# Zero products on TensorE in a six-phase decoder kernel: at phase entries and ends, ahead of first stacks, and in the first loop

## The chip, the core and the metric

The kernel runs on one core of a Trainium2 chip. The metric is the device time of one execution in microseconds (us); less is better. PE is TensorE's matmul stream, DVE the vector engine, ACT the scalar engine, POOL GpSimd, SP the engine that issues most DMAs. TensorE's clock is granted at one of two levels, 1.2 or 2.4 GHz; the profile shows it as PEclk, 0.50 for the lower level and 1.00 for the upper one, or a mean over a stretch.

## The reference

A decoder of six sublayers on x (16 batches, 100 rows, 256 columns), with a context of 361 rows of 192 columns a batch. Each sublayer's output is added to x and normalised.

```python
x = _layernorm(x + L0_attn(x))          # 16 heads, relative positions
x = _layernorm(x + L0_xattn(x, ctx))    # 8 heads, LN on both inputs
x = _layernorm(x + L0_ffn(x))           # gelu, rank 64 on both sides, 1024 wide
x = _layernorm(x + L1_attn(x))          # 16 heads, alibi bias
x = _layernorm(x + L1_xattn(x, ctx))    # 16 heads, masked context
x = _layernorm(x + L1_ffn(x))           # top 2 of 8 experts and a shared one, silu
```

## The kernel before

Six functions run one after the other, each a block of its own: relative_self (tiles s_..., 0 to 258.3 us), cross (c_..., to 606.2), lowrank_ffn (f_..., to 700.2), alibi_self (s_..., to 910.8), masked_cross (c_..., to 1268.0) and experts (m_..., to the end). x stays in SBUF as x_all between them. At the end of a block every engine drains its own work, and all engines meet at a barrier (clear, L50) before any instruction of the next block runs, its DMA issues too. Within a block each engine runs its instructions in the written order, and semaphores join the engines.

relative_self works in units: a unit u is one quarter of the 16 heads (4 heads) of one batch, so there are 64, and four batches make a group. In each unit PE's queue holds, in this order: spread(u) (L212: one product of 100x400 from s_dshift, which puts the negative row maxima of the scores into a bank of PSUM's ring pb, columns 0 to 399), content(u+4) (L199, four score products of the unit that is four ahead), rows(u+3) (L206, four transposes of s_s, the scores with positions added by DVE at L483), side work that a table hands to the unit, and times_v(u-2) (L222). The side work prepares the next group: projections of 128 rows (L173), values (L179), and positions (L187, which wait until ACT has turned the queries, s_qturned L324); two units after a batch's last one it is the transposes of its output (L230). claim(ring, key) takes the next bank of a ring of PSUM banks; if the ring is full it waits until the bank's last reader is done. ACT takes the exponential of the bank in pb, columns 0 to 399, which hold the scores after the four products of content and spread; columns 400 to 511 of that bank hold nothing.

The other phases begin alike. PE waits for constants and weights from DMAs. Then cross does turn(0) (L687, transposes of the normalised context c_cx), key(0, ...) (L696), turnx (L711) and query (L720). lowrank_ffn does turn(0) (L1187), lower(0) (L1194), and then the loop of up (L1205, L1206) and down (L1213, L1214). alibi_self does turn(0) (L1484), four projections (L1493), val of four batches (L1499), and then its first rows (L1508, L1511), which wait for stacks of keys and queries that go out to HBM and come back by DMA (s_kp, s_kstack). masked_cross does the same with key (L1916), turn, query, val and head (L1948). experts begins with transposes (L2419).

Of the kernel before, what the change touches and what calls it, by code (L numbers as in the profile page):

```python
# [15 lines left out]
B, T, D = 16, 100, 256  # L16
# [34 lines left out]


AHEAD0 = 4
ROWS0 = 3
# [25 lines left out]

def relative_self(nc, a, x):

    with ExitStack() as ctx:
# [34 lines left out]
        x_in, xT_in = [sem(f"x_in{g}") for g in range(B // G)], [sem(f"xT_in{g}") for g in range(B // G)]  # L118
        w_in, const_in, table_in = sem("w_in"), sem("const_in"), sem("table_in")
        made, ones_made, v_ones = sem("made"), sem("ones_made"), sem("v_ones")  # L120
        kp_out, qp_out = sem("kp_out"), sem("qp_out")
# [30 lines left out]
        with nc.Block() as block:  # L152
            @block.tensor
            def _(pe):
                mm = nc.tensor.matmul

                def claim(ring, key):
                    count[ring] += 1
                    n = count[ring]
                    fills[key] = (ring, n)  # L160
                    if n > depth[ring]:
                        pe.wait_ge(done[ring], n - depth[ring])
                    return bank_of(key), full[ring]
# [44 lines left out]

                def spread(u):
                    pe.wait_ge(dshift_made, u + 1)  # L210
                    p, signal = claim("pb", ("shift", u))
                    mm(p[0:T, 0:GT], negones[:], dshift[:, u % 4, :], start=True, stop=True).then_inc(signal, 1)  # L212
# [20 lines left out]
                def do(steps):  # L233
                    for name, b, i in steps:
# [6 lines left out]
                        elif name == "out":  # L241
                            epilogue(b)

                pe.wait_ge(const_in, 32)
                pe.wait_ge(w_in, 48)
# [18 lines left out]
                for u in range(NU - LAG0, NU):  # L264
                    times_v(u)
                epilogue(B - 1)

            @block.sync
# [172 lines left out]
            def _(dve):  # L441
# [74 lines left out]
                def do(steps):  # L516
                    for name, b, i in steps:
# [16 lines left out]
                        elif name == "norm":  # L534
                            normalise(b)

                v.memset(v16[:], 1.0).then_inc(v_ones, 1)
                v.memset(negones[:], -1.0).then_inc(made, 1)
# [50 lines left out]

def cross(nc, a, x):  # L590

    with ExitStack() as ctx:
# [73 lines left out]
        with nc.Block() as block:  # L666
            @block.tensor
            def _(pe):
                mm = nc.tensor.matmul

                def claim(ring, key):
# [108 lines left out]
                def do(steps):  # L780
                    for name, b, i in steps:
# [12 lines left out]
                        elif name == "out":  # L794
                            epilogue(b, i)

                pe.wait_ge(const_in, 32)
                pe.wait_ge(consts_made, 2)
                pe.wait_ge(w_in, 16)
                turn(0)  # L800
                key(0, 0)
                key(0, 1)
# [27 lines left out]
                for i in range(3):  # L830
                    epilogue(B - 1, i)

            @block.sync
# [297 lines left out]

def lowrank_ffn(nc, a, x):

    with ExitStack() as ctx:
# [42 lines left out]
        with nc.Block() as block:  # L1177
            @block.tensor
            def _(pe):
                mm = nc.tensor.matmul  # L1180

                def turn(g):
                    for c in range(C):
                        if g >= 1:
                            pe.wait_ge(low_done if c == 0 else turn_done[1], g)
                        for b in range(G):
                            last = nc.tensor.transpose(turn_banks[c][:, b * T:(b + 1) * T], x[:, g * G + b, c * 128:(c + 1) * 128], ident[0:T, 0:T])  # L1187
                        last.then_inc(turn_full[c], 1)
# [29 lines left out]
                def raised(b):  # L1218
# [3 lines left out]
                    mm(out_banks[b % 2][0:T, 0:D], q[:, b // G % 2, b % G * T:(b % G + 1) * T], w["v2"], start=True, stop=True).then_inc(out_full, 1)  # L1222

                pe.wait_ge(const_in, 48)
                turn(0)
                pe.wait_ge(w_in, 16)
                lower(0)
                pe.wait_ge(w_low, 2)
                for g in range(GROUPS2):
# [11 lines left out]
                for b in range((GROUPS2 - 1) * G, B):  # L1241
                    raised(b)

            @block.sync
# [152 lines left out]

def alibi_self(nc, a, x):

    with ExitStack() as ctx:  # L1400
# [63 lines left out]
        with nc.Block() as block:  # L1464
            @block.tensor
            def _(pe):
                mm = nc.tensor.matmul

                def claim(ring, key):
# [84 lines left out]
                def do(steps):  # L1554
                    for name, b, i in steps:
# [8 lines left out]
                        elif name == "out":  # L1564
                            epilogue(b, i)

                pe.wait_ge(const_in, 32)
                turn(0)
# [4 lines left out]
                for b in range(G):  # L1573
                    val(b)
                pe.wait_ge(alibi_in, 48)
                pe.wait_ge(consts_made, 2)
# [8 lines left out]
                for i in range(3):  # L1585
                    epilogue(B - 1, i)

            @block.sync
# [238 lines left out]

def masked_cross(nc, a, x, dst):

    with ExitStack() as ctx:  # L1830
# [64 lines left out]
        with nc.Block() as block:  # L1895
            @block.tensor
            def _(pe):
                mm = nc.tensor.matmul

                def claim(ring, key):  # L1900
# [94 lines left out]
                def do(steps):  # L1995
                    for name, b, i in steps:
# [10 lines left out]
                        elif name == "out":  # L2007
                            epilogue(b, i)

                pe.wait_ge(w_in, 16)  # L2010
                for i in range(C):
# [8 lines left out]
                for i in range(3):  # L2020
                    val(0, i)
                for hg in range(LEAD4):
                    for h in range(4 * hg, 4 * hg + 4):
                        head(0, h)
# [720 lines left out]
```

## Time and profile before

| | before |
|---|---|
| time, median of 3 runs (lowest to highest) | 1621.84 us (1614.6 to 1623.24) |
| profiled execution, its own time | 1625.86 us |
| its span, first to last instruction | 1624.1 us |
| mean granted clock over the span | 0.865 |
| mean granted clock by phase, in order | 0.69, 0.88, 0.72, 0.83, 0.94, 0.96 |
| PE busy, share of the span | 86% |
| DVE / ACT / POOL busy | 53% / 43% / 30% |

The rows below come from this profiled execution; its time is 1.8 us more than its span. A busy share over the whole span mixes six phases with different limits, so the rows are taken from single phases and single stretches of them. In a timeline row, the time in brackets at the end is what the engine stood idle before it, with the work that ended the wait; a row with x8 joins eight instructions of one line that follow each other.

### The profile page before, as it was taken

To read this page: it belongs to the slowest core of one execution; us is meant where nothing else is said; L and a number is where in the kernel's file an instruction comes from. 1 tells how busy PE (TensorE), PEld (TensorE's weight loads), DVE (VectorE), ACT (ScalarE), POOL (GpSimd) and SP (SyncE) were. 2 spreads that over 40 slices of the span, in tenths; PEclk is the share of its full clock that TensorE was granted. 3 is DMA by queue.
4 is the path that set the end of the run, shared out by engine and by line. 5 is a ranking of instruction groups with operands and counts; after the bars stand their busy time and mean duration, and the time that the engine had idled before them with its cause. 6 is when DMAs were issued, how large, how long until landed. Compare 5 with 4: busy or idle time off the path is not lost. (4 is left out here: it accounts for less than half of the span.)

```text
span 1624.1 us, 30993 instructions
## 1 busy us (share of the span) xinstructions
PE 1397.1 (86%) x12234; PEld 1034.6 (64%) x12234; DVE 855.5 (53%) x1884; ACT 694.0 (43%) x1324; POOL 485.6 (30%) x625
## 2 busy tenths in 40 slices
PE   5889894798888977838999579999999599999998
PEld 3656662465556654525656346666666599999998
DVE  2466694565645354624545536565665354444446
ACT  4656631343434325512332135555555254444442
POOL 4244442332323121324545223232322111111112
PEclk8577665899989796868888679999999699999999
DMA  5423101553435210033222164453531300011001
GB/s 162 118 62 85 49 1 63 176 154 105 137 98 156 71 36 31 1 101 100 76 63 69 58 168 138 118 148 103 148 96 51 113 27 27 29 38 38 16 1 42
DMA packets 88898, 132.85 MB, mean 82 GB/s; under 512 B 10315, under 2 KB 71118, under 8 KB 88242
## 3 DMA queue, kind: packets, MB, share of 16 engines
q1 hardware_dynamic: 83826, 126.12, 26.5%
q10 hardware_dynamic: 4928, 4.74, 1.0%
q8 instruction: 99, 1.62, 0.4%
q14 instruction: 45, 0.37, 0.1%
HBM read 94.82 MB, written 35.82 MB: 80 GB/s over the span
## 5 line engine op out<-in xcount | busy, mean ns | idle before, releaser
L2622 DVE TENSOR_TENSOR m_hid_lo<-m_hid,m_hid_hi 128x400 fp32r<-128x400 f32 x144 | 95.3, 662 | 174.1 <-ACT m_hid_hi L2508 169.1
L2223 DVE TENSOR_REDUCE c_shift<-c_pa 100x1 f32<-100x361 f32 x256 | 133.6, 530 | 72.8 <-PE c_pa L1948 70.1
L2154 ACT ACTIVATE c_pT<-c_pb,c_colbias 128x400 f32<-128x400 f32 (+1 forms) x192 | 113.8, 593 | 93.2 <-PE c_pb L1960 92.8
L2504 ACT ACTIVATE m_hid<-m_up 128x400 f32<-128x400 f32 x144 | 72.6, 505 | 168.8 <-PE m_up L2442 165.7
L2454 PE MATMUL m_down<-m_w_hi,m_hid_hi 128*128 128x256 f32 (+1 forms) x468 | 131.0, 280 | 0.7 <-DVE m_hid_lo L2622 0.7
L2454 PE MATMUL m_down<-m_w_hi,m_hid_lo 128*128 128x256 f32 (+1 forms) x468 | 130.8, 280 | 0.0
L2454 PE MATMUL m_down<-m_w_lo,m_hid_hi 128*128 128x256 f32 (+1 forms) x468 | 130.7, 279 | 0.0
L2520 POOL TENSOR_TENSOR m_w_lo<-m_raw,m_w_hi 128x1024 fp32r<-128x1024 f32 x18 | 43.2, 2402 | 262.4 <-ACT m_w_hi L2491 262.4
L1948 PE MATMUL c_pa<-c_kstack,c_qstack 97*100 97x361 bf16 x256 | 85.4, 339 | 11.1 <-DMA c_qstack<-c_qp 11.1
L1020 DVE TENSOR_REDUCE c_shift<-c_pa 100x1 f32<-100x361 f32 x128 | 66.6, 526 | 52.0 <-PE c_pa L729 51.5
L2175 POOL TENSOR_TENSOR c_dshift<-c_ident,c_shift 100x400 bf16<-100x400 f32 x64 | 54.5, 852 | 124.0 <-DVE c_shift L2223 124.0
L398 POOL TENSOR_TENSOR s_dshift<-s_ident,s_shift 100x400 bf16<-100x400 f32 x64 | 55.1, 860 | 117.3 <-DVE s_shift L492 117.3
L947 ACT ACTIVATE c_pT<-c_pb 128x400 f32<-128x400 f32 (+1 forms) x96 | 48.3, 503 | 92.4 <-PE c_pb L742 92.0
L2454 PEld LDWEIGHTS m_down<-m_w_hi,m_hid_hi 128*128 128x128 f32 (+1 forms) x468 | 85.9, 183 | 0.9 <-DVE m_hid_lo L2622 0.9
L2454 PEld LDWEIGHTS m_down<-m_w_lo,m_hid_hi 128*128 128x128 f32 (+1 forms) x468 | 85.8, 183 | 0.4
L2454 PEld LDWEIGHTS m_down<-m_w_hi,m_hid_lo 128*128 128x128 f32 (+1 forms) x468 | 86.0, 184 | 0.0
L1653 ACT ACTIVATE s_pT<-s_pb 100x400 f32<-100x400 f32 x64 | 32.2, 504 | 107.3 <-PE s_pb L1524 107.2
L1670 POOL TENSOR_TENSOR s_dshift<-s_ident,s_shift 100x400 bf16<-100x400 f32 x64 | 54.5, 854 | 75.7 <-DVE s_shift L1726 75.1
L2442 PE MATMUL m_up<-m_x_hi,m_w_hi 128*128 128x400 f32 x288 | 76.6, 347 | 0.0
L2442 PE MATMUL m_up<-m_x_hi,m_w_lo 128*128 128x400 f32 x288 | 76.4, 346 | 0.0
L2508 ACT ACTIVATE m_hid_hi<-m_hid 128x400 fp32r<-128x400 f32 x144 | 76.3, 530 | 0.0
L2442 PE MATMUL m_up<-m_x_lo,m_w_hi 128*128 128x400 f32 x288 | 76.2, 346 | 0.0
(294 smaller groups left out, 3577.3 us busy)
## 6 DMA issues: line engine op xcount, KB each, us to landing
c_kstack<-c_kp SPq DMA_DIRECT2D x192, 181.0 KB, 3.3
c_kp<-c_kpieces SPq DMA_DIRECT2D x32, 543.0 KB, 4.1
s_qstack<-s_qp SPq DMA_DIRECT2D x48, 200.0 KB, 3.8
s_kstack<-s_kp SPq DMA_DIRECT2D x48, 200.0 KB, 3.8
c_qstack<-c_qp SPq DMA_DIRECT2D x48, 200.0 KB, 3.7
m_raw<-in_experts SPq DMA_DIRECT2D x18, 512.0 KB, 3.6
s_qp<-s_qpieces SPq DMA_DIRECT2D x8, 600.0 KB, 3.4
s_kp<-s_kpieces SPq DMA_DIRECT2D x8, 600.0 KB, 5.3
```

The lines of the kernel that those rows point to most:

```text
L398: nc.gpsimd.tensor_tensor(dshift[:, u % 4, :].rearrange("p (h t) -> p h t", h=4), i3, m, ALU.mult).then_inc(dshift_made, 1)
L1020: v.tensor_reduce(shift[:, b % 2, h:h + 1], bank_of(("head", b, h))[0:T, 0:S], AX, ALU.max).then_inc(done["pa"], 1)
L1670: nc.gpsimd.tensor_tensor(dshift[:, d % 4, :].rearrange("p (h t) -> p h t", h=4), i3, m, ALU.mult).then_inc(dshift_made, 1)
L1948: mm(p[0:T, 0:S], qstack[0:97, b // G % 2, h, b % G * T:(b % G + 1) * T], kstack[0:97, b % 3, h, 0:S], start=True, stop=True).then_inc(sig ...
L2154: fn(pT[0:J, u % 3, j, :], bank_of(what)[0:J, 0:GT], ACT.Exp, bias=colbias[0:J, j, b:b + 1], scale=0.25).then_inc(done["pb"], 1)
L2175: nc.gpsimd.tensor_tensor(dshift[:, d % 4, :].rearrange("p (h t) -> p h t", h=4), i3, m, ALU.mult).then_inc(dshift_made, 1)
L2223: v.tensor_reduce(shift[:, b % 2, h:h + 1], bank_of(("head", b, h))[0:T, 0:S], AX, ALU.max).then_inc(done["pa"], 1)
L2442: last = mm(p[:, 0:GT], up_weights(wp, e)[:, c, f * 128:(f + 1) * 128], (x_hi, x_lo)[xp][:, c, g * GT:(g + 1) * GT], start=(k == 0 and c = ...
L2454: last = mm(p[0:n, 0:D], (hid_hi, hid_lo)[hp][:, e % 2, f, t0:t0 + n], down_weights(wp, e)[:, f, :], start=(f == 0 and k == 0), stop=(f == ...
L2504: fn(hid[:, u % 3, :], up_banks[u % 4][:, 0:GT], ACT.Silu).then_inc(hid_made, 1)
L2508: fn(hid_hi[:, e % 2, f, g * GT:(g + 1) * GT], hid[:, (u - 1) % 3, :], ACT.Copy).then_inc(hid_high, 1)
L2622: v.tensor_tensor(hid_lo[:, e % 2, f, g * GT:(g + 1) * GT], hid[:, n % 3, :], hid_hi[:, e % 2, f, g * GT:(g + 1) * GT].bitcast(F32), ALU.s ...
```

## The change

One tile of zeros (still, 128 x 512, bf16) is made once by DVE at the start of relative_self. In each phase but experts, warm(n, bank, at, width) issues n products of 128 rows of it by its own first columns, each into the same columns of a PSUM bank that hold nothing yet, or nothing any more; they signal no semaphore, and nothing reads what they write. They stand in PE's queue at five kinds of place. In relative_self each of the 64 spreads first claims its bank, then issues 8 products of 112 columns into columns 400 to 511 of it, and only then waits for s_dshift. At the start of cross, lowrank_ffn, alibi_self and masked_cross 44, 16, 24 and 16 products of 512 columns stand ahead of PE's first wait; 16 more stand behind turn(0) in cross, and 4 behind lower(0) in lowrank_ffn. In alibi_self 60, and in masked_cross 36, stand behind the first val, ahead of the first scores. At the end of relative_self, cross, lowrank_ffn and alibi_self 20, 20, 20 and 12 stand behind PE's last work, ahead of the barrier. The diff, without the function heads, the repeated copies of warm and the new argument:

```diff
--- before.py
+++ after.py
@@ -50,6 +50,10 @@
     nc.all_engine_barrier()
 
 
+STILL0 = 8
+ENTRY = {"c1": 44, "f2": 16, "s3": 24, "c4": 16}
+STACKS = {"s3": 60, "c4": 36}
+REST = {"s0": 20, "c1": 20, "f2": 20, "s3": 12}
 AHEAD0 = 4
 ROWS0 = 3
 LAG0 = 2
@@ -153,6 +158,10 @@
             @block.tensor
             def _(pe):
                 mm = nc.tensor.matmul
+
+                def warm(n, bank, at, width):
+                    for _ in range(n):
+                        mm(bank[:, at:at + width], still[:, 0:128], still[:, 0:width], start=True, stop=True, skip_group_check=True)
 
                 def claim(ring, key):
                     count[ring] += 1
@@ -207,8 +216,9 @@
                     last.then_inc(signal, 1)
 
                 def spread(u):
+                    p, signal = claim("pb", ("shift", u))
+                    warm(STILL0, p, GT, 112)
                     pe.wait_ge(dshift_made, u + 1)
-                    p, signal = claim("pb", ("shift", u))
                     mm(p[0:T, 0:GT], negones[:], dshift[:, u % 4, :], start=True, stop=True).then_inc(signal, 1)
 
                 def times_v(u):
@@ -241,6 +251,7 @@
                         elif name == "out":
                             epilogue(b)
 
+                pe.wait_ge(still_made, 1)
                 pe.wait_ge(const_in, 32)
                 pe.wait_ge(w_in, 48)
                 do([("query", 0, 0), ("query", 0, 1), ("key", 0, 0), ("key", 0, 1)])
@@ -264,6 +275,7 @@
                 for u in range(NU - LAG0, NU):
                     times_v(u)
                 epilogue(B - 1)
+                warm(REST["s0"], claim("pa", "rest")[0], 0, 512)
 
             @block.sync
             def _(sync):
@@ -534,6 +546,7 @@
                         elif name == "norm":
                             normalise(b)
 
+                v.memset(still[:], 0.0).then_inc(still_made, 1)
                 v.memset(v16[:], 1.0).then_inc(v_ones, 1)
                 v.memset(negones[:], -1.0).then_inc(made, 1)
                 do([("query", 0, 0), ("query", 0, 1), ("key", 0, 0), ("key", 0, 1)])
...
@@ -794,10 +811,12 @@
                         elif name == "out":
                             epilogue(b, i)
 
+                warm(ENTRY["c1"], banks["pb"][0], 0, 512)
                 pe.wait_ge(const_in, 32)
                 pe.wait_ge(consts_made, 2)
                 pe.wait_ge(w_in, 16)
                 turn(0)
+                warm(16, banks["pb"][0], 0, 512)
                 key(0, 0)
                 key(0, 1)
                 turnx(0)
@@ -829,6 +848,7 @@
                     times_v(B - 1, 1, j)
                 for i in range(3):
                     epilogue(B - 1, i)
+                warm(REST["c1"], claim("pa", "rest")[0], 0, 512)
 
             @block.sync
             def _(sync):
@@ -1221,10 +1245,12 @@
                         pe.wait_ge(out_done, b - 1)
                     mm(out_banks[b % 2][0:T, 0:D], q[:, b // G % 2, b % G * T:(b % G + 1) * T], w["v2"], start=True, stop=True).then_inc(out_full, 1)
 
+                warm(ENTRY["f2"], out_banks[0], 0, 512)
                 pe.wait_ge(const_in, 48)
                 turn(0)
                 pe.wait_ge(w_in, 16)
                 lower(0)
+                warm(4, out_banks[0], 0, 512)
                 pe.wait_ge(w_low, 2)
                 for g in range(GROUPS2):
                     for i in range(NF + LAG2):
@@ -1240,6 +1266,7 @@
                             raised((g - 1) * G + i - 2)
                 for b in range((GROUPS2 - 1) * G, B):
                     raised(b)
+                warm(REST["f2"], up_banks[0], 0, 512)
 
             @block.sync
             def _(sync):
@@ -1564,6 +1595,7 @@
                         elif name == "out":
                             epilogue(b, i)
 
+                warm(ENTRY["s3"], banks["pb"][0], 0, 512)
                 pe.wait_ge(const_in, 32)
                 turn(0)
                 pe.wait_ge(w_in, 16)
@@ -1572,6 +1604,7 @@
                         project(name, 0, i, 128 * i + (D if name == "key" else 0))
                 for b in range(G):
                     val(b)
+                warm(STACKS["s3"], banks["pb"][0], 0, 512)
                 pe.wait_ge(alibi_in, 48)
                 pe.wait_ge(consts_made, 2)
                 for hg in range(LEAD3):
@@ -1584,6 +1617,7 @@
                 times_v(B - 1, 3)
                 for i in range(3):
                     epilogue(B - 1, i)
+                warm(REST["s3"], claim("pa", "rest")[0], 0, 512)
 
             @block.sync
             def _(sync):
@@ -2007,6 +2045,7 @@
                         elif name == "out":
                             epilogue(b, i)
 
+                warm(ENTRY["c4"], banks["pb"][0], 0, 512)
                 pe.wait_ge(w_in, 16)
                 for i in range(C):
                     key(0, i)
@@ -2019,6 +2058,7 @@
                     key(1, i)
                 for i in range(3):
                     val(0, i)
+                warm(STACKS["c4"], banks["pb"][0], 0, 512)
                 for hg in range(LEAD4):
                     for h in range(4 * hg, 4 * hg + 4):
                         head(0, h)
...
```


Three places in PE's queue follow. In the rows a tile stands with its shape, and xN counts like instructions in a row.

PE in the loop of relative_self, one unit, before (s_pb is the bank that ACT reads, s_pa holds scores):

```order
L212 MATMUL s_pb<-s_dshift,s_negones 100x400
L199 MATMUL s_pa<-s_qstack,s_kstack 100x100 x4
L206 MATMUL s_pa<-s_ident,s_s 100x100 x4
L187 MATMUL s_pk_0<-s_qturned,s_wstack 100x64 x8
L222 MATMUL s_po<-s_pT,s_v 32x100 x4
```

The same place with the change; line numbers are those of the changed kernel:

```order
L164 MATMUL s_pb<-still 128x112 x8
L222 MATMUL s_pb<-s_dshift,s_negones 100x400
L208 MATMUL s_pa<-s_qstack,s_kstack 100x100 x4
L215 MATMUL s_pa<-s_ident,s_s 100x100 x4
L196 MATMUL s_pk_0<-s_qturned,s_wstack 100x64 x8
L232 MATMUL s_po<-s_pT,s_v 32x100 x4
```

The 8 products stand between the last unit's times_v and the product that waits for s_dshift; nothing else has moved.

PE from the end of relative_self over the barrier into cross, before (the last s_pk row is the last batch's output, c_cx is the normalised context):

```order
L222 MATMUL s_po<-s_pT,s_v 32x100 x12
L230 MATMUL s_pk_0<-s_ident,s_oT 100x128 x4
L152 UNCONDITIONAL_BRANCH
L667 UNCONDITIONAL_BRANCH
L687 MATMUL c_pk_0<-c_ident,c_cx 96x128 x2
L687 MATMUL c_pk_0<-c_ident,c_cx 96x105
L687 MATMUL c_pk_0<-c_ident,c_cx 96x128 x2
L687 MATMUL c_pk_0<-c_ident,c_cx 96x105
L696 MATMUL c_pk_0<-c_cT,c_packed 128x361 x4
```

The same place with the change:

```order
L232 MATMUL s_po<-s_pT,s_v 32x100 x12
L240 MATMUL s_pk_0<-s_ident,s_oT 100x128 x4
L164 MATMUL s_pa<-still 128x512 x20
L157 UNCONDITIONAL_BRANCH
L680 UNCONDITIONAL_BRANCH
L686 MATMUL c_pb<-still 128x512 x44
L704 MATMUL c_pk_0<-c_ident,c_cx 96x128 x2
L704 MATMUL c_pk_0<-c_ident,c_cx 96x105
L704 MATMUL c_pk_0<-c_ident,c_cx 96x128 x2
L704 MATMUL c_pk_0<-c_ident,c_cx 96x105
L686 MATMUL c_pb<-still 128x512 x16
L713 MATMUL c_pk_0<-c_cT,c_packed 128x361 x4
```

20 products stand ahead of the barrier, 44 behind it, and 16 between the transposes and the keys.

PE in alibi_self from the start to the first scores, before (s_xT, s_packed: projections and values; s_alibi: the first rows):

```order
L1493 MATMUL s_pk_0<-s_xT,s_packed 128x400 x8
L1499 MATMUL s_pk_0<-s_packed,s_xT 100x256 x8
L1508 MATMUL s_pa<-s_alibi,s_identb 100x400
L1511 MATMUL s_pa<-s_kstack,s_qstack 100x100 x4
L1508 MATMUL s_pa<-s_alibi,s_identb 100x400
L1511 MATMUL s_pa<-s_kstack,s_qstack 100x100 x4
```

The same place with the change, from the projections on:

```order
L1524 MATMUL s_pk_0<-s_xT,s_packed 128x400 x8
L1530 MATMUL s_pk_0<-s_packed,s_xT 100x256 x8
L1498 MATMUL s_pb<-still 128x512 x60
L1539 MATMUL s_pa<-s_alibi,s_identb 100x400
L1542 MATMUL s_pa<-s_kstack,s_qstack 100x100 x4
L1539 MATMUL s_pa<-s_alibi,s_identb 100x400
L1542 MATMUL s_pa<-s_kstack,s_qstack 100x100 x4
```

The 60 products stand where PE came to the wait for the stacks.

## Rows read from the trace of the kernel before

**Rows 1.** Busy time in relative_self: start:end, length, busy per engine, PEclk.
```profile
0.00:258.30 258.30, 204.13 (x1680) 145.27 (x1680) 153.61 (x314) 139.60 (x225) 102.93 (x125) 0.69 0.26 75
```
**Rows 2.** Busy time in five stretches of relative_self's loop.
```profile
64.90:88.00 23.10, 21.34 (x179) 16.49 (x175) 12.06 (x25) 16.42 (x25) 7.24 (x10) 0.50 0.31 88
121.30:137.00 15.70, 15.02 (x141) 12.24 (x137) 10.75 (x25) 10.71 (x17) 4.89 (x7) 0.50 0.41 109
176.50:202.70 26.20, 24.80 (x227) 20.15 (x224) 16.46 (x37) 19.72 (x30) 9.77 (x14) 0.50 0.18 50
221.90:244.90 23.00, 23.00 (x187) 14.90 (x183) 20.95 (x45) 6.15 (x12) 11.68 (x18) 0.50 0.00 1
93.20:117.00 23.80, 18.80 (x193) 12.60 (x189) 21.08 (x42) 12.45 (x26) 11.57 (x16) 1.00 0.29 79
```
**Rows 3.** PE's timeline in the loop: start, length, line, count, idle before, releaser.
```profile
118.00 0.90 PE L187 MATMUL s_pk<-s_qturned,s_wstack 99*100 99x64 bf16 x8 [3.52 <-ACT s_qturned L324]
...
121.25 0.57 PE L212 MATMUL s_pb<-s_dshift,s_negones 100*100 100x400 bf16 x1
```
**Rows 4.** All 64 products of line L212: ns min/median/max, first and last start.
```profile
L212 PE MATMUL s_pb<-s_dshift,s_negones x64: 334/571/574, 52.4 to 249.2; 100*100 100x400 bf16 x64
```
**Rows 5.** PE's and DVE's drain at the end of relative_self (one each).
```profile
L152 PEldq DRAIN  x1: 1138/1138/1138, 253.0 to 253.0; - x1
...
L152 DVEq DRAIN  x1: 453/453/453, 257.0 to 257.0; - x1
```
**Rows 6.** Timeline of the end of cross: PE's last products, DVE's last operation.
```profile
601.16 1.64 PE L777 MATMUL c_pk<-c_packed,c_onT 128*100 128x256 f32 x4 [0.55 <-DVE c_onT L1031]
...
604.99 0.41 DVE L1040 TENSOR_SCALAR x_all<-c_y,c_mv,c_rstd 100x256 f32<-100x256 f32 x1 [1.05 <-POOL c_rstd L973]
```
**Rows 7.** Timeline of the end of lowrank_ffn: PE's last product, DVE's last operation.
```profile
692.70 1.15 PE L1222 MATMUL f_out<-f_packed,f_q 128*100 128x256 f32 x2 [1.27 <-DVE f_y L1335]
...
699.03 0.41 DVE L1342 TENSOR_SCALAR x_all<-f_y,f_mv,f_rstd 100x256 f32<-100x256 f32 x1 [0.98 <-POOL f_rstd L1301]
```
**Rows 8.** Timeline of the end of alibi_self: PE's last products, DVE's last operation.
```profile
905.44 2.00 PE L1551 MATMUL s_pk<-s_packed,s_onT 128*100 128x256 f32 x4 [0.55 <-DVE s_onT L1736]
...
909.62 0.41 DVE L1746 TENSOR_SCALAR x_all<-s_y,s_mv,s_rstd 100x256 f32<-100x256 f32 x1 [0.74 <-POOL s_rstd L1677]
```
**Rows 9.** PE's timeline at the start of cross.
```profile
268.82 1.41 PE L687 MATMUL c_pk<-c_ident,c_cx 128*96 128x128 f32 x6 [14.72 <-DVE c_cx L1056]
271.33 5.15 PE L696 MATMUL c_pk<-c_cT,c_packed 96*128 96x361 f32 x8 [1.09 <-DVE c_cT L1076]
...
279.37 5.26 PE L720 MATMUL c_pk<-c_xT,c_packed 128*128 128x400 f32 x8 [0.83 <-DVE c_xT L1086]
```
**Rows 10.** PE's timeline at the start of lowrank_ffn.
```profile
621.37 0.67 PE L1205 MATMUL f_up<-f_p_hi,f_v 128*128 128x400 f32 x1 [1.71 <-DVE f_p_lo L1328]
```
**Rows 11.** Busy time in lowrank_ffn's first group.
```profile
621.00:635.70 14.70, 14.34 (x32) 8.20 (x32) 4.20 (x8) 7.25 (x14) 0.00 (x0) 0.50 0.00 1
```
**Rows 12.** PE's timeline at the start of alibi_self.
```profile
705.73 1.60 PE L1484 MATMUL s_pk<-s_ident,x_all 100*128 100x100 f32 x8 [11.88 <-DMA s_neghalf<-in_neghalf]
708.20 8.64 PE L1493 MATMUL s_pk<-s_xT,s_packed 128*128 128x400 f32 x16 [0.87 <-DVE s_xT L1754]
...
738.10 0.54 PE L1508 MATMUL s_pa<-s_alibi,s_identb 100*100 100x400 bf16 x1 [17.05 <-DMA s_kstack<-s_kp]
738.43 0.55 PE L1511 MATMUL s_pa<-s_kstack,s_qstack 96*100 96x100 bf16 x4
```
**Rows 13.** DVE's timeline at the start of masked_cross.
```profile
913.81 10.72 DVE L2267 MEMSET c_qstack<- 1x12800 bf16 x1 [2.72 <-issue]
```
**Rows 14.** PE's timeline at the start of experts.
```profile
1278.47 5.79 PE L2419 MATMUL m_down<-m_ident,m_x 128*128 128x128 f32 x26 [14.89 <-DMA m_rb<-in_rb]
```
**Rows 15.** Busy time in two stretches at the start of experts.
```profile
1280.50:1284.20 3.70, 3.70 (x19) 3.25 (x17) 3.38 (x6) 3.14 (x5) 1.24 (x1) 0.50 0.36 99
1284.20:1287.50 3.30, 3.30 (x19) 3.30 (x19) 3.30 (x4) 1.51 (x3) 2.40 (x1) 1.00 0.13 51
```

More of the change, by code:

```diff
@@ L78, in beside0, with relative_self @@
     return found
-def relative_self(nc, a, x):
+def relative_self(nc, a, x, still):
     with ExitStack() as ctx:
@@ L119, in relative_self @@
         w_in, const_in, table_in = sem("w_in"), sem("const_in"), sem("table_in")
+        still_made = sem("still_made")
         made, ones_made, v_ones = sem("made"), sem("ones_made"), sem("v_ones")
@@ L587, with cross @@
 PACKED1 = [("wq1", 128, [C, D]), ("wk1", CK, [2, D]), ("wv1", CK, [2, D]), ("wo1", 128, [C, D]), ("lat_gb", 128, [4]), ("in_gb", CK, [4])]
-def cross(nc, a, x):
+def cross(nc, a, x, still):
     with ExitStack() as ctx:
@@ L669, in _, with warm @@
                 mm = nc.tensor.matmul
+                def warm(n, bank, at, width):
+                    for _ in range(n):
+                        mm(bank[:, at:at + width], still[:, 0:128], still[:, 0:width], start=True, stop=True, skip_group_check=True)
                 def claim(ring, key):
@@ L1129, with lowrank_ffn @@
 LAG2 = 3
-def lowrank_ffn(nc, a, x):
+def lowrank_ffn(nc, a, x, still):
     with ExitStack() as ctx:
@@ L1180, in _, with warm @@
                 mm = nc.tensor.matmul
+                def warm(n, bank, at, width):
+                    for _ in range(n):
+                        mm(bank[:, at:at + width], still[:, 0:128], still[:, 0:width], start=True, stop=True, skip_group_check=True)
                 def turn(g):
@@ L1395, with alibi_self @@
 PACKED3 = [("wqkv3", 128, [C, 3 * D]), ("bqk3", 128, [4]), ("wo3", 128, [C, D])]
-def alibi_self(nc, a, x):
+def alibi_self(nc, a, x, still):
     with ExitStack() as ctx:
@@ L1467, in _, with warm @@
                 mm = nc.tensor.matmul
+                def warm(n, bank, at, width):
+                    for _ in range(n):
+                        mm(bank[:, at:at + width], still[:, 0:128], still[:, 0:width], start=True, stop=True, skip_group_check=True)
                 def claim(ring, key):
@@ L1825, with masked_cross @@
 PACKED4 = [("wq4", 128, [C, D]), ("wk4", CK, [2, D]), ("wv4", CK, [2, D]), ("wo4", 128, [C, D])]
-def masked_cross(nc, a, x, dst):
+def masked_cross(nc, a, x, dst, still):
     with ExitStack() as ctx:
@@ L1898, in _, with warm @@
                 mm = nc.tensor.matmul
+                def warm(n, bank, at, width):
+                    for _ in range(n):
+                        mm(bank[:, at:at + width], still[:, 0:128], still[:, 0:width], start=True, stop=True, skip_group_check=True)
                 def claim(ring, key):
@@ L2735 @@
     mid = nc.dram_tensor("mid", (B, T, D), F32).ap()
-    with nc.sbuf_tensor("x_all", [T, B, D], F32) as x:
-        relative_self(nc, aps, x)
-        cross(nc, aps, x)
-        lowrank_ffn(nc, aps, x)
-        alibi_self(nc, aps, x)
-        masked_cross(nc, aps, x, mid)
+    with nc.sbuf_tensor("x_all", [T, B, D], F32) as x, nc.sbuf_tensor("still", [128, 512], BF16) as still:
+        relative_self(nc, aps, x, still)
+        cross(nc, aps, x, still)
+        lowrank_ffn(nc, aps, x, still)
+        alibi_self(nc, aps, x, still)
+        masked_cross(nc, aps, x, mid, still)
     experts(nc, aps, mid, out)
```

## Prediction

> **What bounds the kernel now.** I read the granted clock by phase first: it is 0.83 or more in four of six phases, but 0.69 in relative_self [rows 1]. Then I cut that phase into stretches of one clock level. In four stretches PE runs at half clock and is the engine with least room: busy 21.34 of 23.10, 15.02 of 15.70, 24.80 of 26.20 and 23.00 of 23.00 us. In the stretch at full clock PE is busy 18.80 of 23.80 us and DVE leads with 21.08 [rows 2]. So PE at half clock bounds the four, and DVE would bound them next; in the fourth DVE is already at 20.95 of 23.00. The clock falls in each of the first three groups right after PE has stood about 3.5 us for the first turned queries [rows 3]. The median product of L212 takes 571 ns, the half-clock duration; so at least 32 of the 64 units run at half clock [rows 4].
>
> At the other phases' entries the reader is to see a long wait for a DMA or for DVE, and behind it dense products at half clock: 5.15 and 5.26 us in cross [rows 9], 14.34 of 14.70 us in lowrank_ffn [rows 11], 8.64 us in alibi_self [rows 12]. At the ends DVE finishes some us behind PE [rows 5 to 8].
>
> **Price of one product.** Two lines of 400 bf16 columns start 0.33 us apart at half clock (738.10 to 738.43) [rows 12]. A product of 512 columns is thus about 0.43 us, and 0.21 at full clock; 8 products of 112 columns are 0.74 us a unit, and 0.37. These are estimates from that row. The memset that makes the tile is one instruction: 512 columns at the rate of DVE's 10.72 us for 12800 [rows 13] are 0.4 us, once, at the start; I take 0.
>
> **The loop: 0, between -14 and +20.** At full clock the 0.37 us a unit fits: about nine units lie in the 23.80 us stretch, 3.3 us in all, and PE has 5.0 idle [rows 2]. Without that idle time it would be added. At half clock it doesn't fit. With 32 units at 0.74 us the products are 23.7 us; PE's idle time in the four stretches is 1.76 + 0.68 + 1.40 + 0 = 3.8 us [rows 2]. If the clock never rose earlier for them, the loop would be 20 us longer. The best case is full clock soon after each stall: ACT is next there, with 16.42, 10.71 and 19.72 us, so the three stretches could lose at most 6.7, 5.0 and 6.5 us. That is 18.2 us; half of 2.5 us is lost in each before the clock is back, 3.7 in all, which leaves about 14. The fourth stretch, where DVE's 20.95 us leave 2 us at most, I don't add. The two nearest rows point opposite ways. PE with no idle at all stayed at half clock for 23.00 us in the fourth stretch [rows 2], where the work is narrow: transposes of 100 rows and products into 32 columns. But 3.7 us of dense work brought 1.00 at the start of experts [rows 15]. A unit with 896 columns of 128-row products lies between. I expect the clock to come back some units earlier than now, in the middle of each group, and the units before to pay 0.74 us each; for six such units 4.5 us, and two or three long ones at 1.5 to 2 us less gain the same. Unit 2's stall stays, for the products of its spread stand ahead of that wait and end long before it does. I take 0.
>
> **Which instructions count for the clock.** The transposes at the start of experts, 26 in 5.79 us, are all that PE did there before the clock stood at 1.00 [rows 14, 15]: transposes bring the full clock here. The Trainium skill, page "TensorE: Matmul & The Clock Gate", section "Part 4: PE-mode transpose", says that the full clock doesn't engage for transposes, which don't count as busy in the same way. By that rule a unit of the loop, with four transposes, has less that counts, and the products would more likely be too few: the +20 above. By the row it isn't so, and the measurement decides.
>
> **The ends: +6, between +2.7 and +16.5.** A block ends when each engine has drained. PE's drain in relative_self lasts from 253.0 for 1138 ns, so to the end of its last product at 254.14; DVE's ends at 257.45 [rows 5]. PE has 3.3 us to spare there. In cross its last product ends at 602.80 and DVE at 605.40: 2.6 us [rows 6]; in lowrank_ffn 693.85 and 699.44: 5.6 [rows 7]; in alibi_self 907.44 and 910.03: 2.6 [rows 8]. 20 products are 4.3 us at full clock and 8.5 at half, 12 are 2.6 and 5.1. What is over holds up the barrier, and behind it the first DMA of the next phase, for which everything waits. All at full clock: 1.0 + 1.7 + 0 + 0 = 2.7; all at half: 5.2 + 5.9 + 2.9 + 2.5 = 16.5. PE has been at work for 1 to 2 us before, so of the 3.7 us of dense work that preceded the rise at the start of experts [rows 15] I take 2.5 us, six products, at half and the rest at full: 5.5 us for 20 and 3.8 for 12, so 2.2 + 2.9 + 0 + 1.2 = 6.3; I take +6.
>
> **The entries: -10.5.** *cross*: PE waits until 268.82, DVE being late [rows 9]; 44 products at full clock are 9.5 us from about 258.5 and end before it. Then turn, key and query run at full clock and lose half of 1.41, 5.15 and 5.26 us, 5.9 together; but PE waits 1.09 us for DVE behind turn, and the 16 products last 3.4, so 1.7 us or more is lost again, and ACT and DVE, which copy out between them, keep part of the rest. I take -3, between -5 and +5 (at half clock the 44 last 18.8 us and end 8 us late). *lowrank_ffn*: 4 products fill the 1.71 us in which PE waits for DVE [rows 10], and the clock should come early in the first group, which now runs 14.34 us at half [rows 11]: at best 5.9 us less if it comes after 3 us, and ACT with 7.25 us and DVE take over some of it. I take -3.5, between -6 and 0. *alibi_self*: 24 products are 5.2 us at full clock and fit ahead of 705.73; the turn loses 0.8 and the projections up to 4.3 us [rows 12], on the chain from the projected pieces through HBM to the stacks at 738.10. POOL and the DMAs keep their own time: -3.5. The 60 products are 12.8 us of a 17.05 us wait [rows 12], so PE stands idle again for some 4 us ahead of the first scores: -0.5. If they last as at half clock, 25.6 us, they are late instead. *masked_cross*: DVE's memset takes 10.72 us and blocks DVE's part behind the first keys [rows 13]; faster keys only wait longer: 0.
>
> **Sum.** 0 + 6 - 3 - 3.5 - 4 + 0 = -4.5 us, so 1625.86 becomes 1621.4 for the profiled execution. The median of the runs, 1621.84, is 4.0 lower; the forecast is 1617 us.
>
> **Rivals.**
> *The clock returns right after each stall.* For it: one short dense burst was enough in experts [rows 15]. Against it: rows 2's fourth stretch. The loop gives -14, the total 1603.
> *The loop's products don't lift the clock and are paid in full.* This is the other side. For it: a PE without idle at 0.50 [rows 2]. Against it: these products use all rows, which the work there doesn't. +20 in the loop, the total 1637; it decides once the loop loses more than 12.5 us, some 17 units' worth.
> *Transposes don't count* (the page's rule above). The same 1637; rows 14 speak against it.
> *Zeros don't wake the clock, or not at the entries.* The change then doesn't do what it says: the ends at half clock cost 16.5, entries gain nothing: 1625.86 + 16.5 - 4.0 = 1638. Nothing in the trace shows a product of zeros; that it runs through PE like any other speaks against it.
>
> **How the numbers follow.** Forecast 0.50, its own range 1609 to 1627 (the ends by 4 us either way, entries by 4, the loop by 6); early return 0.22; paid in full 0.16; transposes 0.04; zeros 0.08. A change of 0.5%, 8.1 us, is about what a measurement of this kernel can tell from none: below 1613.7 faster, above 1630.0 slower. Faster is the early return and 0.14 of the forecast: 0.36. Slower is 0.17: a good half of the last three, with smaller amounts of the same mechanisms on the near side. The same 0.47. The range for 8 in 10 is 1602 to 1632.
>
> **What would show it.** In the changed profile: relative_self at a clock well above 0.69, with units of L212 about 0.7 us longer until it rises; if no stretch with PE full at 0.50 is left, the early return holds. PE's drain ending behind DVE's at the end of relative_self and cross, by 2 to 3 us. Keys in cross at 2.6 us, the first group of lowrank_ffn partly at 1.00, the projections of alibi_self at 4.3 us. I am wrong if the loop moves by over 10 us either way, or if the barriers don't wait for the products.

## The result and the profile after

The median of 20 runs is 1627.11 us (1613.27 to 1636.71), that of 20 runs of the kernel before 1617.70 (1612.14 to 1628.42). The ratio is 1.0048, with a 95% interval of 1.0025 to 1.0072: some 8 us slower. The profiled execution took 1626.66 us, close to the median; the one of before, 1625.86, lay 8 us above its own median. The two profiles thus differ by 0.8 us only. Phase by phase, a gain against the profile of before can be that profile's own slowness, so gains are also held against the other profiles, further down.

The granted clock rose from 0.865 to 0.912, and the kernel got slower. The view of busy times over relative_self and over stretches of its loop (columns as in [rows 1, 2]):

```profile
0.00:270.90 270.90, 217.84 (x2211) 163.19 (x2212) 154.43 (x315) 140.14 (x225) 102.91 (x125) 0.79 0.27 72
65.30:84.50 19.20, 18.52 (x180) 15.72 (x178) 9.52 (x20) 12.40 (x19) 5.10 (x7) 0.50 0.38 98
224.00:252.00 28.00, 22.29 (x334) 16.67 (x332) 26.23 (x58) 7.62 (x15) 14.61 (x21) 1.00 0.01 2
```

The phase is 13 us longer than before, at a clock of 0.79 instead of 0.69 [rows 1]. Stretches at 0.50 are left in the first three groups, again behind the wait in unit 2, with PE busy 18.52 of 19.20 us in the first. The last group now runs at 1.00 for most of its length (the last row) and won only 0.3 us: DVE is busy 26.23 of 28.00 us. The product of spread, all 64 of them, which answers to [rows 4]; the columns are ns min/median/max:

```profile
L222 PE MATMUL s_pb<-s_dshift,s_negones x64: 334/335/542, 53.5 to 260.0; 100*100 100x400 bf16 x64
```

So most units now run at full clock, and yet are not faster. PE's timeline in a unit at half clock, and in one at full clock:

```profile
65.30 0.54 PE L222 MATMUL s_pb<-s_dshift,s_negones 100*100 100x400 bf16 x1
...
67.94 0.93 PE L164 MATMUL s_pb<-still 128*128 128x112 bf16 x8
68.66 0.54 PE L222 MATMUL s_pb<-s_dshift,s_negones 100*100 100x400 bf16 x1
...
104.41 0.57 PE L164 MATMUL s_pb<-still 128*128 128x112 bf16 x8
104.81 0.33 PE L222 MATMUL s_pb<-s_dshift,s_negones 100*100 100x400 bf16 x1
...
107.19 0.33 PE L222 MATMUL s_pb<-s_dshift,s_negones 100*100 100x400 bf16 x1
```

The same two units before:

```profile
64.87 0.57 PE L212 MATMUL s_pb<-s_dshift,s_negones 100*100 100x400 bf16 x1
...
67.53 0.57 PE L212 MATMUL s_pb<-s_dshift,s_negones 100*100 100x400 bf16 x1
...
101.53 0.37 PE L212 MATMUL s_pb<-s_dshift,s_negones 100*100 100x400 bf16 x1
...
103.54 0.37 PE L212 MATMUL s_pb<-s_dshift,s_negones 100*100 100x400 bf16 x1
```

At half clock a unit takes 3.36 us from one L222 to the next (65.30 to 68.66), where the same unit took 2.66 before (64.87 to 67.53): 0.70 more, and the 8 products stand there for 0.72 (67.94 to 68.66). At full clock the unit at 104.81 takes 2.38 us (to 107.19), 0.37 more than the 2.01 before (101.53 to 103.54); its products take 0.40 (104.41 to 104.81). PE has no idle time ahead of any of these rows.

Unit by unit against the profile of before, from start to start of this product: units 3 to 7 of the first three groups lost 3.5, 2.5 and 1.2 us, units 8 and 9 won 0.9, won 1.1 and lost 1.7, units 10 to 15 lost 1.2, 1.0 and 1.7, units 0 to 2 won 0.8 in all three together, and the last group won 0.3. That is 9.7 us for the loop. (Units are counted from 0 to 15 within each group.)

The drains at the end of relative_self (as [rows 5]):

```profile
L157 PEldq DRAIN  x1: 5927/5927/5927, 264.8 to 264.8; - x1
...
L157 DVEq DRAIN  x1: 453/453/453, 267.1 to 267.1; - x1
```

PE's ends at 264.8 + 5.93 = 270.73, DVE's at 267.55: the 20 products hold up the barrier by 3.2 us. At the end of cross (as [rows 6]), PE's last work, the products, DVE's last work, and the first DMA of the next phase (a few of PE's records are missing from a trace; of the 20 products 19 are on record):

```profile
608.02 1.08 PE L794 MATMUL c_pk<-c_packed,c_onT 128*100 128x256 f32 x4 [0.55 <-DVE c_onT L1051]
...
609.16 4.26 PE L686 MATMUL c_pa<-still 128*128 128x512 bf16 x19
...
611.29 0.41 DVE L1060 TENSOR_SCALAR x_all<-c_y,c_mv,c_rstd 100x256 f32<-100x256 f32 x1 [1.05 <-POOL c_rstd L993]
614.21 0.36 SPq L1273 DMA_DIRECT2D f_ident<-in_ident  x1
```

The products end at 613.4, DVE at 611.70: 1.7 us. In lowrank_ffn DVE is later than PE (0), in alibi_self PE by 0.7 us. Together 5.6 us in this profile.

PE's timeline at the entries of cross (L686 to L737), lowrank_ffn (L1229) and alibi_self (L1524 to L1539), which answers to [rows 9, 10, 12]:

```profile
281.83 0.80 PE L704 MATMUL c_pk<-c_ident,c_cx 128*96 128x128 f32 x6 [0.55 <-DVE c_cx L1076]
282.47 3.62 PE L686 MATMUL c_pb<-still 128*128 128x512 bf16 x16
285.93 2.60 PE L713 MATMUL c_pk<-c_cT,c_packed 96*128 96x361 f32 x8
...
291.42 4.60 PE L737 MATMUL c_pk<-c_xT,c_packed 128*128 128x400 f32 x8 [1.20 <-DVE c_xT L1106]
...
628.23 0.42 PE L1229 MATMUL f_up<-f_p_hi,f_v 128*128 128x400 f32 x1 [0.54 <-DVE f_u L1375]
...
711.02 2.92 PE L1524 MATMUL s_pk<-s_xT,s_packed 128*128 128x400 f32 x8 [0.88 <-DVE s_xT L1788]
714.11 2.96 PE L1524 MATMUL s_pk<-s_xT,s_packed 128*128 128x400 f32 x8 [0.16 <-DVE s_qrest L1793]
...
738.76 0.54 PE L1539 MATMUL s_pa<-s_alibi,s_identb 100*100 100x400 bf16 x1 [4.56 <-DMA s_kstack<-s_kp]
```

In cross turn takes 0.80 instead of 1.41 and the keys 2.60 instead of 5.15; but the 16 products move the keys from 13.0 us after the phase's start to 14.3. The queries are at half clock again for the most part (4.60). The first spread comes 1.6 us earlier than before, counted from the phase's start. In lowrank_ffn up starts at full clock. In alibi_self the projections take 6.0 us with their wait instead of 8.64, and the first scores come 2.7 us earlier; they still begin at half clock (0.54), as PE stood 4.56 us between the 60 products and them.

From barrier to barrier, in the profiles: relative_self 257.7 us before and 270.9 after, cross 347.9 and 342.7, lowrank_ffn 94.1 and 89.4, alibi_self 210.5 and 209.6, masked_cross 358.1 and 358.1, experts 355.7 and 354.0.

### The profile page after: what moved, and what is told of

The parts are those of the page before. It is cut to its first block and busy times, and to the rows that moved or that the text cites. A ratio compares the mean times of both kernels' runs of the same rounds, so it can differ in the third digit from the quotient of the medians.

```text
span 1624.8 us, 32524 instructions
## 1 busy us (share of the span) xinstructions
PE 1445.9 (89%) x13025; PEld 1065.1 (66%) x13034; DVE 855.7 (53%) x1885; ACT 694.0 (43%) x1324; POOL 484.9 (30%) x625
```

## The experiments

Each was compared with runs of the kernel before on the same chip; the interval is the 95% one of the ratio. Edits are against the changed kernel; lines of the same kind that go out at several places stand once.

**Parts of the change alone.** *Only the loop's products*:

```diff
-ENTRY = {"c1": 44, "f2": 16, "s3": 24, "c4": 16}
-STACKS = {"s3": 60, "c4": 36}
+ENTRY = {"c1": 0, "f2": 0, "s3": 0, "c4": 0}
+STACKS = {"s3": 0, "c4": 0}
-                warm(16, banks["pb"][0], 0, 512)
-                warm(4, out_banks[0], 0, 512)
-                warm(REST["s0"], claim("pa", "rest")[0], 0, 512)
...
```

> Only the 8 products of 112 columns ahead of each spread in relative_self stay; all other products are out. Theory A (the loop's products are the loss: 0.69 us in each unit at half clock, 0.37 in a unit at full clock whose pace PE sets): relative_self ends about 10 us later than in the profile of before, at 268 us, and the time is about 10 us (0.6%) above before. Theory B (the loop is even and the products at the phase ends are the loss): relative_self within 2 us of 258.3 and the time within 0.2% of before.

Measured: ratio 1.0023 (0.9998 to 1.0047). relative_self ended at 263.9 us, 6.2 later than in the profile of before. The units at half clock took 3.35 and 3.36 us, as in the changed kernel; here the clock came back in unit 8 of the third group and stayed. Unit by unit, as for the changed kernel, that is 6.9 us. The direction is A's, with less than its 10 us. B's 2 us in relative_self are out by the trace; the time alone doesn't exclude B, as its interval just reaches no change.

*All but the loop's products*:

```diff
-                    warm(STILL0, p, GT, 112)
```

> The loop's products are out; those at entries, ahead of first stacks and at phase ends stay. Theory A: entries give back about 7 us and the ends cost 5 to 6 (PE's drain ends 3, 1.7, 0 and 0.7 us after DVE's), so 0 to 3 us below before. Theory B: still slower than before by 5 us or more.

Measured: ratio 1.0001 (0.9980 to 1.0022). This is A's outcome, entries and ends about even, and excludes B's 5 us. In lowrank_ffn most of the gain was gone, as PE's timeline shows at the 4 products behind lower and the first ups:

```profile
616.47 1.03 PE L1203 MATMUL f_out<-still 128*128 128x512 bf16 x3
620.47 0.42 PE L1228 MATMUL f_up<-f_p_hi,f_v 128*128 128x400 f32 x1 [2.98 <-DVE f_p_lo L1354]
...
623.07 0.70 PE L1229 MATMUL f_up<-f_p_lo,f_v 64*128 64x400 f32 x1
```

With turn and lower at full clock the 4 products end 3 us before DVE is ready; the first ups are at full clock, and soon they are at half (0.70 at 623.07). The phase took 93.1 us here, against 89.4 in the changed kernel's profile, where lower ran at half clock, PE waited only 0.54 us, and the ups stayed at full clock.

*Only the entries' products and those ahead of first stacks* (both edits, of the loop and of the ends, together):

> Only the products at the entries and ahead of first stacks stay; the loop's and those at the ends are out. Theory A: 6 to 8 us (0.4 to 0.5%) below before, cross about 2 us, lowrank_ffn about 4.5 and alibi_self about 2 us shorter than in the profile of before; without the ends' products the 44 products of cross start at half clock and last about 11.5 us, still ahead of 268.8. Theory C (entry products win nothing that lasts, since the phases wait for DMA and DVE later on): within 2 us of before.

Measured: ratio 0.9986 (0.9966 to 1.0006). Less than A's 6 to 8 us, and C isn't excluded. alibi_self took 206.8 us, 3.7 less than before, cross 346.9, 1.0 less, and lowrank_ffn 96.0, 1.9 more, for the reason above (PE stood 2.93 us ahead of the ups). In cross the 44 products, which start at half clock here, last some 12 us, and turn, right behind them, comes 1.9 us later after the barrier than before. A difference of 4 us in alibi_self is no proof of a gain: it took 206.6 to 211.3 us in the five profiles in which nothing of it was changed.

*Only the ends' products* (the loop's and the entries' out):

> Only the 20, 20, 20 and 12 products ahead of the four barriers stay. Theory A (whatever lasts beyond DVE's last work holds up the barrier): PE's drain ends 2 to 3 us after DVE's in relative_self, 1.7 in cross, 0 in lowrank_ffn and about 1 in alibi_self, and the time is 5 us (0.3%) above before. Theory F (a clock kept up over the barrier gives it back at the next phase's start): within 2 us of before.

Measured: ratio 1.0021 (0.9997 to 1.0045), in relative_self with these drains:

```profile
L157 PEldq DRAIN  x1: 4927/4927/4927, 253.0 to 253.0; - x1
...
L157 DVEq DRAIN  x1: 453/453/453, 255.3 to 255.3; - x1
```

PE's ends at 257.9, DVE's at 255.75, 2.2 us apart; in cross 2.8, in lowrank_ffn 0, in alibi_self 1.0. The hold-up is shown in the trace, 6.0 us in sum; the time, 0.2% slower, is in line with it, but its interval just reaches no change and doesn't exclude F.

**Twice the loop's products**:

```diff
-STILL0 = 8
+STILL0 = 16
```

with entries and ends out.

> As the run with the loop's products alone, with 16 instead of 8 products of 112 columns ahead of each spread. Theory A (a price per product, paid by each unit that PE paces): a unit at half clock 1.4 us longer than before instead of 0.69, one at full clock 0.75 longer, relative_self at 272 us or more. Theory G (8 were too few to bring the clock back, 16 are enough): no unit at half clock later than the second one after each stall, and relative_self not later than 264 us, as with 8.

Measured: ratio 1.0038 (1.0010 to 1.0065), relative_self 262.4 us. A's 272 us is wrong: with 16 the clock came back already in the unit behind the stall. G holds in part: relative_self stays below its 264 us, but the clock fell once more, at unit 6 in the first two groups and at unit 9 in the third. PE's timeline in the first group:

```profile
67.52 0.54 PE L221 MATMUL s_pb<-s_dshift,s_negones 100*100 100x400 bf16 x1
...
70.36 0.33 PE L221 MATMUL s_pb<-s_dshift,s_negones 100*100 100x400 bf16 x1
...
72.63 0.33 PE L221 MATMUL s_pb<-s_dshift,s_negones 100*100 100x400 bf16 x1
...
75.31 0.72 PE L195 MATMUL s_pk<-s_qturned,s_wstack 99*100 99x64 bf16 x8 [1.45 <-ACT s_qturned L334]
...
77.92 0.54 PE L221 MATMUL s_pb<-s_dshift,s_negones 100*100 100x400 bf16 x1
```

The first product of spread is at half clock (0.54), the next at full (0.33), and after a wait for ACT, 1.45 us, it is at half again. Unit 4 takes 2.27 us (70.36 to 72.63) with its 16 products, against 2.66 before at half clock without any; but unit 13, at full clock before, takes 2.77 instead of 2.01. So the price per product is right, and 16 buy the clock earlier than 8. Against the profile of before, units 3 to 9 won 1.5, 1.4 and 0.5 us in the three groups, and units 10 to 15 lost 2.4, 2.2 and 1.7: what the earlier clock gives is paid out again in units that for the most part had the full clock anyway.

**The same zeros in PE's wait instead of its work.** 16 products ahead of the wait in unit 2, the one that each fall of the clock follows; the loop's, entries' and ends' products are out:

```diff
                 def positions(g, k):
-                    pe.wait_ge(q_turned, g * POSFILLS + k + 1)
                     p, signal = claim_side(("pos", g, k))
+                    if g > 0 and k == 0:
+                        warm(16, p, 0, 512)
+                    pe.wait_ge(q_turned, g * POSFILLS + k + 1)
```

> None of the change's products; instead 16 products of 512 columns stand in PE's queue ahead of its 3.5 us wait for the first turned queries, three times, in the bank that the position products then overwrite. Theory D (that wait is what drops the clock in relative_self): no fall at units 2, PE at full clock until other waits come, 8 to 14 us below before, relative_self at 245 to 250 us. Rival: the clock falls all the same some us later, because the units there are too thin for it, and the time is within 3 us of before; the products lie in a wait and cost at most 0.5 us each time.

Measured: ratio 0.9958 (0.9929 to 0.9986), relative_self 251.2 us. PE's timeline from the products to the next long wait for turned queries:

```profile
59.63 3.40 PE L163 MATMUL s_pk<-still 128*128 128x512 bf16 x15
63.06 0.56 PE L197 MATMUL s_pk<-s_qturned,s_wstack 99*100 99x64 bf16 x8
...
71.71 0.53 PE L197 MATMUL s_pk<-s_qturned,s_wstack 99*100 99x64 bf16 x8 [1.43 <-ACT s_qturned L335]
```

The busy times in the stretch behind the filled wait and in the one after it:

```profile
64.90:72.40 7.50, 5.41 (x91) 4.25 (x83) 4.60 (x9) 7.50 (x12) 3.25 (x4) 1.00 0.75 202
72.40:84.90 12.50, 11.22 (x91) 8.32 (x83) 7.22 (x16) 8.16 (x14) 4.00 (x6) 0.59 0.23 56
```

The products last 3.40 us and the positions start right behind them; the clock stays at 1.00 until 72.4. Then it falls, behind a wait of 1.43 us for the same work of ACT; in the other two groups it is down by units 5 and 6. So D is right that the fall at unit 2 goes with that wait, in all three groups. Its sizes are missed: 251.2 us is above its 245 to 250, and 0.42% is 7 us where it said 8 to 14. The rival is right that the clock falls again soon after.

*Four smaller waits for turned queries filled too*:

```diff
+                    if g > 0:
+                        warm({0: 16, 1: 2, 3: 1, 4: 1, 5: 6}.get(k, 0), p, 0, 512)
```

> As the run that fills the 3.5 us wait for the first turned queries (16 products of 512 columns), with 2, 1, 1 and 6 more ahead of the second, fourth, fifth and sixth wait for turned queries in each group: there PE stood 0.58, 0.38, 0.28 and 1.43 us in that run, and the clock fell again. Theory D: with these filled too the full clock lasts beyond the sixth unit, relative_self at 245 us or less and 4 us or more below the run with one wait filled. Rival: the units behind are too thin and the clock falls all the same; relative_self 250 us or more.

Measured: ratio 0.9903 (0.9864 to 0.9941), relative_self 244.5 us. The busy times over the phase, and behind unit 2 of the first three groups:

```profile
0.00:244.50 244.50, 193.46 (x1752) 129.77 (x1758) 154.97 (x315) 139.20 (x225) 102.83 (x125) 0.82 0.29 79
64.90:84.90 20.00, 17.55 (x217) 12.31 (x211) 13.54 (x28) 18.12 (x28) 7.92 (x11) 1.00 0.41 112
112.60:131.80 19.20, 15.71 (x185) 10.96 (x182) 14.24 (x31) 15.71 (x25) 7.99 (x12) 0.91 0.40 104
163.80:182.90 19.10, 15.31 (x183) 10.93 (x178) 13.94 (x30) 15.61 (x24) 8.03 (x12) 0.82 0.30 83
```

In the first group the clock is at 1.00 where it was 0.50 [rows 2], and ACT, at 18.12 of 20.00 us, is now the busiest engine there. In the other two it still falls for a while, and again in unit 9. The length of a wait doesn't decide that by itself: in unit 8 of the first and of the second group PE stood for the same time, and the product of spread behind it ran at full clock in the first and at half in the second, as PE's timeline shows:

```profile
81.33 0.53 PE L197 MATMUL s_pk<-s_qturned,s_wstack 99*100 99x64 bf16 x8 [1.46 <-ACT s_qturned L335]
...
82.10 0.37 PE L222 MATMUL s_pb<-s_dshift,s_negones 100*100 100x400 bf16 x1
...
130.98 0.53 PE L197 MATMUL s_pk<-s_qturned,s_wstack 99*100 99x64 bf16 x8 [1.46 <-ACT s_qturned L335]
...
131.82 0.57 PE L222 MATMUL s_pb<-s_dshift,s_negones 100*100 100x400 bf16 x1
```

Five filled waits hold 26 products a group, 78 in all; the change's loop had 512 shorter ones.

*One filled wait with the entries.* The products at the starts of cross, lowrank_ffn and alibi_self stay at 44, 16 and 24; behind turn in cross there are 8 instead of 16, behind lower in lowrank_ffn 18 instead of 4; there are none in masked_cross or ahead of first scores:

> The filled 3.5 us wait of relative_self, with the entries' products of cross (8 instead of 16 behind turn), lowrank_ffn (18 instead of 4 behind lower, to last for the whole wait of 2.9 us for DVE and not end ahead of it) and alibi_self; none in masked_cross, ahead of first scores, in each unit of the loop or at phase ends. Theory A: 0.6 to 0.9% (10 to 14 us) below before, 4 us below the run with the filled wait alone. Theory C (entries win nothing that lasts): like the run with the filled wait alone.

Measured: ratio 0.9928 (0.9899 to 0.9956), within A's range; but the interval meets that of the filled wait alone (0.9929 to 0.9986), so the time doesn't exclude C. The trace shows a gain: cross took 340.8 us and lowrank_ffn 85.6, below all five profiles in which nothing of these phases was changed (345.2 to 349.7, and 89.0 to 94.2). In lowrank_ffn the 18 products last until the ups, which stay at full clock, as PE's timeline shows:

```profile
603.08 4.05 PE L1202 MATMUL f_out<-still 128*128 128x512 bf16 x18
606.80 0.50 PE L1227 MATMUL f_up<-f_p_hi,f_v 128*128 128x400 f32 x1
607.23 0.45 PE L1228 MATMUL f_up<-f_p_lo,f_v 64*128 64x400 f32 x1
```

**Together.** Five filled waits and these entries; then the same with 6 more products ahead of the tenth wait, in unit 8 (`9: 6` in the table).

> The five filled waits for turned queries (1.0% below before) together with the entries' products as in the run with one filled wait and entries (0.3% below the same without entries). If the two add, 1.2 to 1.5% below before, 1597 to 1602 us. If the entries' gain is only where the clock happens to fall in a run, like the five filled waits alone, 0.9 to 1.0% below.

> The same with 6 more products ahead of the tenth wait for turned queries, where PE stood 1.46 us in the run with five filled waits (unit 8 of a group); in that run's second group the clock fell behind it, in unit 9. Theory D: no unit at half clock between the stall of unit 2 and the group's end in the first two groups, and up to 3 us below the other run of this pair. Rival: the filled wait changes nothing or the products are late and hold up unit 8: same or up to 1 us above.

Measured: 0.9874 (0.9825 to 0.9923) and 0.9849 (0.9814 to 0.9883). That is the size of both gains added, but the first interval also meets that of the five filled waits alone (0.9864 to 0.9941), so the times don't show that they add. Nor do they show that the second is better than the first, as their intervals overlap; its profile has relative_self at 239.4 us and no unit at half clock between units 2 and 15 of the first two groups, as the busy times there show (in the third the clock fell once, in unit 5):

```profile
62.00:98.00 36.00, 32.03 (x360) 22.05 (x363) 25.36 (x50) 28.69 (x48) 16.55 (x21) 1.00 0.38 104
112.00:148.00 36.00, 30.75 (x347) 21.35 (x347) 27.76 (x57) 26.72 (x45) 15.56 (x21) 1.00 0.37 104
```

By its median this is the fastest version: 1595.76 us (1585.96 to 1600.72) against 1620.05 of before on the same chip, 1.5% faster, with no products ahead of every unit's spread and none ahead of a barrier.

## Why the prediction was wrong

**The loop** is the step that failed: taken as 0, it cost 9.7 us in the changed kernel's profile and 6.9 with the loop's products alone, both unit by unit. Its price was right (0.74 forecast, 0.70 measured in a unit at half clock), and so was the place where the clock falls. Two parts of the term were mis-sized. What an earlier rise would give back was put at as much as six units pay: units 8 and 9 gave 0.9 and 1.1 us back in two groups and lost 1.7 in the third, where the clock came back in unit 7 and fell again in unit 9. And products at full clock were called hidden, since nine of them, 3.3 us, were less than PE's 5.0 us of idle time in a stretch [rows 2]: units whose pace PE sets paid 0.37 each all the same, and units 10 to 15 lost 1.0 to 1.7 us a group, since the idle time stands in other units. That a stretch has idle time doesn't say that it lies where the new work does. The row that spoke for an early return was also read too short: the 3.7 us of dense work [rows 15] are only its later part. PE's transposes there begin at 1278.47 [rows 14], so 5.7 us of dense work ran at half clock before 1284.2.

**The ends**: forecast 6, in the trace 5.6 (3.2, 1.7, 0 and 0.7 against 2.2, 2.9, 0 and 1.2). The mechanism is right: the barrier does wait for PE's products. That the sum comes so close is in part luck, for the terms missed both ways: in relative_self, where the mean clock was 0.67 from 264 to 271 us, the hold-up was larger than forecast, and in cross, where the products took 4.26 us, at full clock, it was smaller. With the ends alone the time was 0.2% slower, which isn't clear of no change.

**The entries**: forecast -10.5. In cross the first spread came 1.6 us earlier, where 3 was forecast, and in alibi_self the first scores 2.7, where 4 was; lowrank_ffn as a whole phase won 4.7 in this profile, where 3.5 was forecast, but not in the runs without the loop's products, as the 4 products end too early where turn and lower are at full clock. The interval of the entries alone, 0.3% faster to 0.1% slower, lies below 10.5 us throughout; this term was too large by half or more. That alibi_self's gain shrank to 0.9 us by its end, and cross's grew to 5.2, was not followed up; phases that no edit touches differ as much between profiles. In the five in which nothing of these phases was changed, cross took 345.2 to 349.7 us, lowrank_ffn 89.0 to 94.2 and alibi_self 206.6 to 211.3. The changed kernel's 89.4 in lowrank_ffn and 209.6 in alibi_self lie inside; only its 342.7 in cross lies below. What its entries gave in those two phases is thus not shown by these times.

**masked_cross** 0, as forecast: 358.1 and 358.1.

**The sum** was -4.5 and is about +8 (4 to 12 by the interval). The median lies inside the range of 1602 to 1632, but the change went the other way, and it is the loop that makes the kernel slower: with its products out it is even with before. By the times of the partial runs the loop costs 4 us, the ends 3, and the entries give 2, each give or take 3 or 4; by the profile the loop costs 9.7 and the ends 5.6, which would leave the entries some 7. Which split holds is open. The rival that came nearest is the one on the other side, products paid in full; it was right on the price and wrong that the clock stays down. The rival of an early return failed for 8 products, and the double shows that 16 bring the clock sooner, though it falls once more in each group, and too dear. Zeros do count for the clock: the rival that says otherwise is out by the filled waits.

**Transposes**: no run here separates what the loop's transposes count for the clock; the row of experts [rows 14, 15] is all there is on them.

## What to carry to other kernels

A product that does nothing belongs in a wait that the trace shows ahead of a fall of the clock, at the length of that wait: read which idle time each fall follows, fill that, and look for the next fall. Put into units that the same engine paces, at half clock or at full, it is paid in full (0.70 and 0.37 us a unit here), and a higher mean clock by itself says nothing about the time: here it rose from 0.865 to 0.912 and the kernel got slower. Ahead of a barrier, anything that outlasts the last engine's work is added to the total, and a wait filled only in part lost the clock here all the same (2.98 us were left in lowrank_ffn, 4.56 in alibi_self).

## What was not expected of the hardware

The falls of before followed waits of 3.5 us [rows 3]; with those filled, a wait of 1.43 us between the loop's units was followed by one, at 72.4 us, and with this filled too the clock stayed up in the first group. Yet of two waits of 1.46 us in one run, at the same place of two groups, only the second was followed by a fall; why is open. The same code spread widely: the end of DVE's drain in relative_self came between 255.75 and 258.45 us in the four profiles with no products in its loop, and runs of one kernel differ by over 1%, so that a part worth 3 us was not told from none by 12 runs.
